# Gated cross-attention block with a quantized FFN on one core: the order of small VectorE, GpSimd and ScalarE tasks, and keys moved in rows of 401 columns

**Profile.** One profiled execution on the slowest core, in us unless ns is written; L12 is line 12 of the kernel. 1 busy time (PEld: TensorE's weight loads), 2 busy tenths in 40 slices (PEclk: granted clock), 3 DMA queues, 4 the chain that ended last, 5 costly groups with the idle time before them and its releaser, 6 DMA issues.

```text
span 255.9 us, 4603 instructions
## 1 busy us (share of the span) xinstructions
PE 200.2 (78%) x1352; PEld 108.3 (42%) x1352; DVE 157.3 (61%) x376; ACT 125.7 (49%) x258; POOL 55.8 (22%) x76
## 2 busy tenths in 40 slices
PE   0462796786999929889969998999699989974653
PEld 0331532421654513366525446654345544443431
DVE  4423276779465695858656588677677945236652
ACT  2121123110465633765551895564379577975090
POOL 5741410400591200010223001130510122001230
PEclk9999579875599976999995999999999999999595
DMA  5678994175643173057215602932182021000011
GB/s 195 226 257 133 152 174 65 31 127 108 127 51 105 24 130 36 5 117 102 76 42 117 73 1 62 168 87 62 39 128 26 3 85 41 3 0 4 1 41 41
DMA packets 19758, 20.90 MB, mean 82 GB/s; under 512 B 2460, under 2 KB 16950, under 8 KB 19478
## 3 DMA queue, kind: packets, MB, share of 16 engines
q1 hardware_dynamic: 18198, 16.81, 34.7%
q0 software_dynamic: 672, 3.02, 3.3%
q10 hardware_dynamic: 864, 0.79, 2.3%
HBM read 8.83 MB, written 1.07 MB: 39 GB/s over the span
## 4 chain that ended last, share of the span: by engine, by line
PE 52%; DVE 19%; issue 7%; ACT 4%; POOL 1%; DVEq 0%; ACTq 0%; POOLq 0%
PE oacc L1215 11%; PE abank L1188 9%; PE bpair L1203 8%; PE fbank L1156 5%; DVE mx L812 5%; PE ebank L1273 3%; PE fbank L1166 3%; PE fbank L1145 2%; PE ebank L1246 2%; PE fbank L1137 2%; DVE hf L768 2%; PE ebank L1265 2%; DVE kr L805 2%; DVE hq L767 1%; PE abank L1203 1%
## 5 line engine op out<-in xcount | busy, mean ns | idle before, releaser
L812 DVE TENSOR_REDUCE mx<-abank 128x1 f32<-128x401 f32 x128 | 71.2, 572 | 29.3 <-PE abank L1188 28.2
L623 ACT ACTIVATE pT<-bpair 128x512 f32<-128x512 f32 x112 | 60.7, 594 | 29.6 <-PE bpair L1203 29.0
L1188 PE MATMUL abank<-kst,qst 97*128 97x401 bf16 x128 | 46.2, 366 | 9.7 <-DVE mx L812 8.4
L1215 PE MATMUL oacc<-pT,vaug 128*32 128x256 f32 x512 | 42.2, 402 | 1.0 <-ACT pT L623 1.0
L1203 PE MATMUL bpair<-qst,kst 100*128 100x256 bf16 x224 | 35.5, 282 | 1.0 <-issue 1.0
L1188 PEld LDWEIGHTS abank<-kst,qst 97*128 97x128 bf16 x128 | 12.7, 100 | 39.3 <-DVE mx L812 20.0
L1156 PE MATMUL fbank<-wa,cT 128*128 128x256 f32 (+1 forms) x64 | 22.0, 483 | 6.9 <-DVE kr L805 5.4
L1203 PEld LDWEIGHTS bpair<-qst,kst 100*128 100x128 bf16 x224 | 21.5, 100 | 10.6 <-issue 2.6
L427 POOL TENSOR_TENSOR rs<-rs,minus_half 128x2 f32<-128x2 f32 x6 | 4.3, 718 | 75.7 <-DVE rs L768 75.7
L1215 PEld LDWEIGHTS oacc<-pT,vaug 128*32 128x32 f32 x512 | 10.6, 109 | 19.5 <-ACT pT L623 9.7
L1145 PE MATMUL fbank<-cT,wa 128*128 128x401 f32 x40 | 15.7, 514 | 3.9 <-DVE kr L805 2.2
(11 more groups left out here) (187 smaller groups left out, 262.7 us busy)
## 6 DMA issues: line engine op xcount, KB each, us to landing
kst<-kp SPq DMA_DIRECT2D x48, 128.0 KB, 4.9
qst<-qp SPq DMA_DIRECT2D x54, 64.0 KB, 2.5
cT<-ctxT_dram SPq DMA_DIRECT2D x6, 401.0 KB, 3.3
xs<-x_dram SPq DMA_DIRECT2D x6, 256.0 KB, 2.9
w1f<-w1T_dram POOLq DMA_DIRECT2D x1, 1024.0 KB, 5.0
w2f<-w2T_dram POOLq DMA_DIRECT2D x1, 1024.0 KB, 7.2
xres<-x_dram SPq DMA_DIRECT2D x4, 256.0 KB, 2.6
wa<-w_attn_dram SPq DMA_DIRECT2D x1, 768.0 KB, 6.1
```

The costliest lines, as they stand in the source:

```text
L623: nc.scalar.activation(pT[:, u % 2, half * 512:(half + 1) * 512], bank, ACT.Exp).then_inc(p_done, 1)
L812: nc.vector.tensor_reduce(mx[:, t * HEADS + h:t * HEADS + h + 1], abank[w % 2][:, 0:CH], AX.X, ALU.max).then_inc(mx_done, 1)
L1188: mm(abank[w % 2][:, 0:CH], qst[p][0:ROWS_A, h, t * P:(t + 1) * P], kst[p][0:ROWS_A, h, 0:CH], start=True, stop=True).then_inc(a_filled, 1)
L1215: last = mm(oacc[32 * s:32 * s + VW, g * TOK:(g + 1) * TOK], vaug[p][:, t, 4 * g + s], pT[:, u % 2, s * TOK:(s + 1) * TOK], start=(t == 0) ...
```

**Old kernel.**

| | us |
|---|---|
| median of 3 runs | 259.46 |
| lowest, highest | 257.89, 259.5 |
| profiled execution, own time | 257.87 |
| its span in the profile | 255.9 |
| busy: TensorE, VectorE, ScalarE, GpSimd | 200.2, 157.3, 125.7, 55.8 |

**Task.**

```python
x = layernorm(x0); xr = rmsnorm(x, norm_w)
q = xr @ wq.T; k = ctx @ wk.T; v = ctx @ wv.T          # 16 heads of 16
p = softmax(where(mask, q @ k.T / 4, -inf))            # 256 tokens x 1601 keys
a = sigmoid(xr @ wg.T) * ((p @ v) @ wo.T)
x1 = x0 + tanh(g_xattn) * a
xq = clip(round(layernorm(x1) / s1), -8, 7)            # 4-bit steps
h  = relu(s1 * sw1 * (xq @ W1q.T) + b1q)               # 256 x 1024
hq = clip(round(h / s2), 0, 15)
out = x1 + tanh(g_ffn) * (s2 * sw2 * (hq @ W2q.T) + b2q)
```

**Modification.**

- GpSimd computes the residual's power (`rsqrt_residual`) before both low key parts instead of between them, and adds the bias to the residual (`add_bias`) only after the first half of the new maximum's parts is made.
- In a loop step VectorE rounds the residual after maximum 17 instead of before the rest of the second key half.
- The constants of the FFN are made in six pieces between maxima, the first after maximum 9, the last after maximum 28, instead of in one block after maximum 18.
- ScalarE copies the rows of the new maximum (`maximum_rows`) before it copies the attention output (`o_copy`), not after.
- `kp` holds 401 columns and the DMAs move 401 columns for each head; the zeros of the 111 columns behind them are written once into each `kst` by VectorE, at the start, instead of by GpSimd into `kp`.

```diff
-        kp = sb("kp", [P, 3, 2, KP], BF16)
+        kp = sb("kp", [P, 3, 2, CH], BF16)
...
-                eng.dma_start(kst[p][HD * r:HD * (r + 1), 8 * e:8 * e + 8, :], kp[:, part, e]).then_inc(kst_in[e], 16)
+                eng.dma_start(kst[p][HD * r:HD * (r + 1), 8 * e:8 * e + 8, 0:CH], kp[:, part, e]).then_inc(kst_in[e], 16)
...
-            make(nc.gpsimd.memset(kp[:, :, :, CH:], 0.0), pad_done)
...
-            def low_parts(n, between=None):
+            def low_parts(n, first=None):
...
                 nc.gpsimd.tensor_tensor(qp[:, 2], qr[:], qp[:, 1], ALU.subtract).then_inc(ql_done, 1)
+                if first is not None:
+                    first()
                 for o in range(2):
-                    if o == 1 and between is not None:
-                        between()
...
                     low_parts(i + 2, lambda: rsqrt_residual(i - 1))
+                    pool.wait_ge(mpart_done[0], i + 2)
                     add_bias(i - 1)
...
                 if ahead:
+                    maximum_rows(n, 1)
                     o_copy(i)
-                    maximum_rows(n, 1)
...
                 k_rest(m, 0)
                 maxima(n, 14, 15)
-                round_residual(f)
                 k_rest(m, 1)
                 maxima(n, 15, 16)
                 new_maximum(n, 0)
                 maximum_parts(n, 0)
-                maxima(n, 16, 26)
+                maxima(n, 16, 17)
+                round_residual(f)
+                maxima(n, 17, 26)
...
             nc.vector.memset(mstate[:], 0.0).then_inc(tab_done, 1)
+            nc.vector.memset(kst[0][0:ROW_MASK, :, CH:], 0.0).then_inc(pad_done, 1)
 
             q_rest(0)
+            nc.vector.memset(kst[1][0:ROW_MASK, :, CH:], 0.0).then_inc(pad_done, 1)
...
             maxima(1, 0, 7)
             q_rest(2)
-            maxima(1, 7, 14)
+            maxima(1, 7, 9)
+            small_constants()
+            maxima(1, 9, 11)
+            bias_in_steps()
+            maxima(1, 11, 14)
...
-            maxima(1, 16, 18)
-            (the block of constants, 19 instructions)
-            maxima(1, 18, 32)
+            maxima(1, 16, 19)
+            sign_of_bias()
+            maxima(1, 19, 22)
+            split_of_bias()
+            maxima(1, 22, 25)
+            rounded_bias()
+            maxima(1, 25, 28)
+            scaled_bias()
+            maxima(1, 28, 32)
```

More of the change, by code:

```diff
@@ L338, in moves @@
                 sp.wait_ge(km_done, 2 * n + e + 1)
-                sp.wait_ge(pad_done, 1)
+                sp.wait_ge(pad_done, 2)
                 move_keys(sp, p, e)
@@ L479, in low_parts @@
                     after(pool, kst_in[o], n * MOVES)
-                    nc.gpsimd.tensor_tensor(kp[:, 2, o, 0:CH], kr[:, o], kp[:, 1, o, 0:CH], ALU.subtract).then_inc(kl_done, 1)
+                    nc.gpsimd.tensor_tensor(kp[:, 2, o], kr[:, o], kp[:, 1, o], ALU.subtract).then_inc(kl_done, 1)
             def hold():
@@ L579, in k_high @@
                 after(sc, kst_in[o], n * MOVES)
-                nc.scalar.activation(kp[:, 0, o, 0:CH], fbank[:, 0:CH], ACT.Copy).then_inc(kh_done, 1)
+                nc.scalar.activation(kp[:, 0, o], fbank[:, 0:CH], ACT.Copy).then_inc(kh_done, 1)
             def k_middle(n, o):
                 sc.wait_ge(kr_done, 2 * n + o + 1)
-                nc.scalar.activation(kp[:, 1, o, 0:CH], kr[:, o], ACT.Copy).then_inc(km_done, 1)
+                nc.scalar.activation(kp[:, 1, o], kr[:, o], ACT.Copy).then_inc(km_done, 1)
             def v_rows(n, p, t):
@@ L702, in _ @@
             sc.wait_ge(km_done, 1)
-            sc.wait_ge(pad_done, 1)
+            sc.wait_ge(pad_done, 2)
             move_keys(sc, 0, 0)
@@ L804, in k_rest @@
                 after(dve, kl_done, 2 * n)
-                tt(kr[:, o], fbank[:, 0:CH], kp[:, 0, o, 0:CH], ALU.subtract).then_inc(kr_done, 1)
+                tt(kr[:, o], fbank[:, 0:CH], kp[:, 0, o], ALU.subtract).then_inc(kr_done, 1)
             def maxima(n, first, last):
@@ L995, in _, with small_constants, bias_in_steps, sign_of_bias @@
             scale_rows(2)
+            def small_constants():
+                dve.wait_ge(tanh_done, 1)
+                dve.wait_ge(c_in, 32)
+                link(tt(cst[:, 6:8], scl[:, 2:4], cst[:, 2:4], ALU.mult))
+                link(nc.vector.reciprocal(cst[:, 10:12], cst[:, 6:8]))
+                link(nc.vector.reciprocal(cst[:, 13:15], scl[:, 2:4]))
+                link(tt(cst[:, 8:9], cst[:, 6:7], cst[:, 14:15], ALU.mult))
+                link(tt(cst[:, 9:10], cst[:, 7:8], cst[:, 1:2], ALU.mult))
+                link(ts(cst[:, 12:13], cst[:, 0:1], 0.5, None, ALU.mult))
+            def bias_in_steps():
+                dve.wait_ge(b_in, 32)
+                link(ts(bw[:, 0, 0:FT], bb[:, 0:FT], cst[:, 10:11], None, ALU.mult))
+                link(ts(bw[:, 0, FT:], bb[:, FT:], cst[:, 11:12], None, ALU.mult))
+                link(ts(bw[:, 0], bw[:, 0], 2.0 ** 31, -2.0 ** 31, ALU.min, ALU.max))
+            def sign_of_bias():
+                link(ts(bw[:, 1], bw[:, 0], 0.0, None, ALU.is_ge))
+                link(ts(bw[:, 1], bw[:, 1], 2.0, -1.0, ALU.mult, ALU.add))
+                link(tt(bw[:, 2], bw[:, 0], bw[:, 1], ALU.mult))
+            def split_of_bias():
+                link(ts(bw[:, 3], bw[:, 2], HALF_ROUND, None, ALU.min))
+                link(tt(bw[:, 2], bw[:, 2], bw[:, 3], ALU.subtract))
+                link(ts(bw[:, 3], bw[:, 3], HALF_ROUND, None, ALU.add))
+            def rounded_bias():
+                link(stt(bw[:, 4], bw[:, 3], -HALF_ROUND, bw[:, 2], ALU.add, ALU.add))
+                link(tt(bw[:, 4], bw[:, 4], bw[:, 1], ALU.mult))
+            def scaled_bias():
+                link(ts(cb1[:], bw[:, 4, 0:FT], cst[:, 8:9], None, ALU.mult))
+                ts(beta[:], bw[:, 4, FT:], cst[:, 9:10], None, ALU.mult).then_inc(const_done, 1)
             maxima(1, 0, 7)
             q_rest(2)
-            maxima(1, 7, 14)
+            maxima(1, 7, 9)
[3 more added lines that the diff above has]
+            maxima(1, 11, 14)
             k_rest(2, 0)
```

**Effect.** The edit saved 4.1% of the run time.

| | before | after |
|---|---|---|
| median, us | 258.67 (4 runs) | 247.82 (4 runs) |
| lowest, highest | 257.8, 259.5 | 246.68, 248.2 |
| ratio, 95% interval | | 0.9586 [0.9543, 0.9629] |
| profiled execution, own time | 257.87 | 246.68 |
| its span | 255.9 | 245.0 |

The kernel is 10.85 us faster, and so is the profiled execution (10.9 us of span). The slices of the page after, 6.1 us each, show where TensorE's clock no longer falls: the 0.5 of the slice at 134.4 to 140.8 us before has no counterpart. Behind 86 us the clock is full up to the last three slices, which look as before.

A forecast was written before the change was run, and what follows sets the result against it. TensorE was taken to be held up by VectorE's written order, waiting for a reduced bank or the rest of a key half. Terms 3 + 5.3 - 1 + 1.5 + 0.5 = 9.3 us off 259.46 gave about 250.2 us, range 246 to 255.5.

The forecast's parts named there:

- The loop: Both loop steps: VectorE no longer waits 2.81 us for the power, so TensorE's gate product starts 2.6 us earlier; 5.3 us gained.
- term of minus 1 us: Loop steps: the 1.6 us rounding, now before maximum 18, may hold a bank back; 1 us lost in all.
- The constants: First step: six pieces fall partly into idle time, the last four meet little slack; 3 us won of 5.9.
- The clock: TensorE at 134.4 to 140.8 us and behind the constants: shorter pauses give back about 1.5 us of lowered clock.
- The swap of ScalarE's copies: Rows of the maximum no longer wait for the 1.02 us output copy, three times, but the copy comes later; 0.5 us gained.
- The key moves: Shorter key moves and the two memsets lie in idle time; nothing gained.
- The rival of the prediction: Rows of 802 bytes land later than 4.9 us, every block's maxima wait for keys; about 263 us; chance of slower 0.03.

**Why the prediction was right in its total, and where a step of it was not.**

The forecast was a gain of 9.3 us, to 250.2 us, with a range of 246 to 255.5. Measured were 247.82 us, 10.85 less than the kernel before in the same comparison. The gain has two main causes of about the same size. One is the order of GpSimd's tasks in the loop: with the loop steps alone put back the kernel took 253.03 us, 5.2 more. The other is the split of the constants: with them back in one block it took 253.07 us.

- **The loop, forecast 5.3 us for the earlier key half and 1.5 for the clock, less 1 for the rounding, 5.8 in all.** The mechanism is right. GpSimd made the residual's power behind a low key part that it could not start yet, VectorE's rounding waited 2.8 us for the power, and the rest of the second key half, on which TensorE's gate product hangs, stood behind the rounding. With the loop steps put back the two steps were 2.9 and 2.0 us longer, 4.9 in all. With nothing but the power moved to the front in the kernel before, that kernel took 250.29 us against 258.5, and 6.1 us of this lay in the two loop steps. Between the profiles before and after the two steps went from 48.2 and 46.1 to 44.1 and 43.5 us, 6.7 us: 0.8 of it is the swap below, and about 1 is the clock of that execution of the kernel before. Its half level lasted on through the value and score products behind the gate product (1.08 and 1.00 us instead of 0.64 and 0.60); with the loop steps put back it did not, behind an equal pause of 2.5 us.
- **But the credit was given to both moves, and one of them costs.** The prediction had the key half start 2.6 us earlier through the new order as a whole, and took 1 us off because the rounding in its new place may hold a bank of scores back. With the rounding put back in front of the key half, GpSimd's order kept, the kernel took 245.2 us. The power is then there when VectorE is free, and the rounding fits almost wholly into the 1.8 us in which VectorE waits for the high key part. Moved behind the maximum it gains 0.4 us at each key half and makes the next scores wait 1.34 and 1.28 us; the two loop steps are 1.0 and 0.9 us longer. So the term of minus 1 us was too small: these waits are 2.6 us, and the move as a whole costs 1.9.
- **The constants, forecast 3 us: the size came near by luck, the steps to it were wrong.** The prediction let the first two pieces fall into idle time and the last four meet little slack. It was the other way round. From the close of block 0's maxima to the second key half of block 2 (the stretch with the first two pieces) the changed kernel takes 25.5 us instead of 22.9, a loss of 2.7. From there to the close of block 1's maxima it takes 16.3 instead of 22.1, a gain of 5.8 in every kernel with the last four pieces. The net 3.1 us hold for this pair only: in two kernels that reached the first step as late as the kernel before, the loss was 1.4 us, and against them the block in one piece made the step 4.5 us longer. The loss of the first piece is a collision with GpSimd: three tiny products of two tensors took 0.74, 0.94 and 1.07 us, each until GpSimd's running instruction ended, while the two reciprocals between them took 0.17. With the two pieces two maxima later the products took 0.15 to 0.16 us and the kernel 246.56 us, which by time alone is not clear of 247.82.
- This is what the Trainium skill's page "SBUF — State Buffer", section "SBUF: two separate sides", describes: VectorE and GpSimd share a port pair that is "an exclusive lock, not a bandwidth split", and VectorE needs it for an instruction with two SBUF inputs while GpSimd's instruction reads SBUF. The trace agrees: the same product of two 128x1 columns took 0.94 us beside a GpSimd instruction and 0.16 us with GpSimd idle.
- **The clock, forecast 1.5 us.** It fits loop step 1, which became 4.1 us shorter where loop step 2 became 2.6. The granted clock of the stretch from 126 us on was 0.79 on average before, with the gate product at the half level of 1.2 GHz behind a pause of 2.5 us; it is 1.00, the 2.4 GHz level, with a pause of 0.4 us or less. The gate's eight products took 4.0 us and now 2.2. It does not fit loop step 2, whose equal pause left the clock at 1.00. Behind the constants the clock fell as well, after a pause of 4.8 us. With the six pieces it stays full there, but falls for a short time behind the first piece (the key product took 2.40 us instead of 1.51); this is in the stages' 5.8 and 2.7 us.
- **Not forecast: a stage before the loop that nothing touched.** From block 1's key half to the close of block 0's maxima the profiled execution took 12.7 us instead of 14.6, mainly since the first gate product ran at the full clock (1.89 instead of 3.44 us). Of eight profiled kernels three show 12.7 or 12.8 and five 14.6, among them both with and without the change. So nothing ties this to the change, and it is luck in the profiled pair. About 1.2 us of it is given back in the first step, where VectorE then comes to the constants earlier and meets three collisions instead of two (41.8 against 40.6 us). How the executions without a profile fared is not known.
- **The later bias addition, not in the forecast,** was not run alone. Without it, after the power moved first, two tiny steps of the new maximum's parts took 0.96 and 1.19 us beside GpSimd in loop step 1; with it, and the rounding in its old place as well, they took 0.17 and 0.75. The loop steps of these two kernels (44.0 and 44.2 against 43.1 and 42.6 us) leave about 0.8 us for it in each step, once the swap is taken off the second.
- **The swap of ScalarE's copies, forecast 0.5 us**, gave 0.84 us at the boundary between the loop steps. At the entry of the loop it gave nothing: there TensorE's next scores wait 1.0 us in both orders.
- **The key moves, forecast nothing**, were shown only together with the swap: with both put back the kernel took 250.69 us, 2.9 more, of which the swap's boundary explains 0.84; the profiled spans differ by 1.9. Whether the shorter rows are worth nothing or up to 2 us stays open. The rival of the prediction, that rows of 802 bytes land later, is wrong: they landed in 4.2 to 4.3 us in every kernel that has them, the longer rows in 4.5 to 4.9. The two clears in VectorE's start took 1.54 us each and lay in idle time.

**What to carry to other kernels.**

When one engine waits for a small result of another, look first at what the other has queued ahead of it. Here GpSimd stood idle in front of a product whose input was late, while the input of the 0.7 us power was there; moving the power to the front was worth 6 us in two loop steps (about 1 of it the clock of one execution) without any change on the waiting engine. Once the wait is gone, a task may fit where it stood, so try each move alone; here the second took back 1.9 us. A long block between steps of a double-buffered chain is best cut in pieces, but a piece of many tiny products of two SBUF tensors belongs where GpSimd is idle.

**What the runs showed of the hardware that was not expected.**

- Tiny VectorE products of 128x1 and 128x2 took up to 1.07 us instead of 0.16 beside a GpSimd instruction of 1.1 us; reciprocals of the same size kept their 0.17 us. But one input alone was no protection: the rounding of two 128x256 tiles, with one tensor as input, took 1.49 instead of 0.73 us beside GpSimd's bias addition.
- Equal code after an equal pause of 0.6 us got either level of TensorE's clock: the same gate product before the loop took 1.89 us in three profiled kernels and 3.4 to 3.6 us in five. Below are TensorE's rows before and after. A gain of under 2 us in one profile has to be looked for in a stage that the change touches.

```profile
49.17 3.44 PE L1166 MATMUL fbank<-wa,xnT 128*128 128x256 f32 x8
```

```profile
49.41 1.89 PE L1190 MATMUL fbank<-wa,xnT 128*128 128x256 f32 x8
```
